# New orders of all engines in the attention stage and the local stage, with key scaling and token shift on GpSimd

### Which function is being tuned?

```python
# attention, eight times:
Q = elu(x @ Wq + bq) + 1;  K = elu(x @ Wk + bk) + 1;  v = x @ Wv + bv
V = Q * sum_s(K * v) / (Q * sum_s(K) + 1e-6)
x = layernorm(gelu(V @ Wo + bo) + x)
x = layernorm(gelu(gelu(x @ Wf1 + bf1) @ Wf2 + bf2) + x)
# local, twice:
h = shift_token(x)            # the upper 64 features come from the token before
q, k, v = split(h @ wqkv)     # 8 heads of 64
q, k = rotary_xpos(l2norm(q) * qs, l2norm(k) * ks)
x = x + local_attention(q, k, v) @ wo
h = layernorm(shift_token(x)) @ w1 + b1
x = x + (a * gelu(g)) @ w2 + b2       # a, g = split(h)
```

### What was edited?

Attention stage: the orders on all four engines are rewritten. The products of q and k get semaphores of their own, the four products of the hidden layer are no longer issued in pairs but one by one between other work, and three of the four second products move to the following step. Each engine does the same operations on the same tiles as before.

Local stage: the query is no longer scaled ahead of its transposition; its norm enters as the scale of the exponential and in the negative maximum. The key is scaled by GpSimd. The shifted tokens of a whole sequence are written by VectorE in two copies, and GpSimd splits each chunk of them in two fp32r parts. GpSimd computes the power for keys and queries in two halves. The second half of the scores, the sums of the output and the residual move to a later chunk, so the pipeline is one chunk deeper on VectorE, and the loops have their last sequence written out.

```diff
 # attention, TensorE: the new order of one step
+            if there[6]: second_product(1, at - 6)
+            if there[4]: transposes(T1, [y1 ...], t1_mm)
+            if there[6]: second_product(2, at - 6)
+            if there[5]: first_product(0)
+            if there[6]: second_product(3, at - 6).then_inc(f2_mm, 1)
+            if there[0]: pe.matmul(bank[:, KB, :], ...); pe.matmul(bank[:, QB, :], ...)
+            if there[5]: first_product(1)
+            if there[7]: transposes(T2, [xn2 ...], u2_mm)
+            if there[3]: pe.matmul(bank[:, F, :], w_o[:, :], qv[:, seq(n, 3), :], ...)
+            if there[5]: first_product(2)
+            if there[4]: transposes(T1, [xn1 ...], u1_mm)
+            if there[5]: first_product(3)
+            if there[6]: transposes(T2, [y2 ...], t2_mm)
+            if there[5]: second_product(0, at - 5)
+            if there[0]: pe.matmul(bank[:, VB, :], ...)
...
 # local, VectorE: taken out
-                    dve.tensor_copy(hs_hi[0:64, p, :], low)
-                    dve.tensor_copy(hs_hi[64:P, p, first:P], high).then_inc(hs_hi_done, 1)
...
-                    dve.tensor_tensor(hs_lo[0:64, p, :], low, hs_hi[0:64, p, :].bitcast(F32), ALU.subtract)
-                    dve.tensor_tensor(hs_lo[64:P, p, first:P], high, hs_hi[64:P, p, first:P].bitcast(F32), ALU.subtract).then_inc(hs_done, 1)
...
-                    scaled(0).then_inc(qnq_done, 1)
-                    scaled(1).then_inc(qn_done, 1)
 # local, VectorE: new, once a sequence
+            def shifted_tokens(n):
+                dve.tensor_copy(y[0:64, :], xw[0:64, n, :])
+                dve.tensor_copy(y[64:P, 1:T], xw[64:P, n, 0:T - 1]).then_inc(ys_done, 1)
 # local, VectorE: the new order of one chunk
+                if one: ra = ra + rb                     # then_inc(sm_done)
+                if four: residual of chunk - 4
+                if three: rsum = 1 / psum of chunk - 3
+                if two: masked_max(1, ..., at - 2, ...)
+                if three: on = values of chunk - 3 * rsum
+                if now: rotate(Q, 0); rotate(K, 1); ss = sums of squares
+                if one: masked_max(0, ..., at - 1, ...)
 # local, the norm of the query
+                    dve.scalar_tensor_tensor(out=nmx[:, part], in0=mx[:, part], scalar=-1.0, in1=rs[:, cc, part], op0=ALU.mult, op1=ALU.mult).then_inc(neg_done, 1)
+                        a = act.activation(pb[:, c % 2, h, :], sm[:, h, :], ACT.Exp, bias=nmx[:, h:h + 1], scale=rs[:, cc, h:h + 1],
+                                           accum_out=psum[:, c % 2, h:h + 1])
 # local, GpSimd
+            def shift_in(c, j):
+                cols_of, p = slice(c * P, (c + 1) * P), c % 2
+                pool.wait_ge(v_mm, did(j - 2))
+                pool.tensor_copy(hs_hi[:, p, :], y[:, cols_of]).then_inc(hs_hi_done, 1)
+                pool.wait_ge(hs_hi_done, did(j))
+                pool.tensor_tensor(hs_lo[:, p, :], y[:, cols_of], hs_hi[:, p, :].bitcast(F32), ALU.subtract).then_inc(hs_done, 1)
...
+                    pool.tensor_tensor(kn[:, :].rearrange("p (h d) -> p h d", d=L_DH), ra[:, 1, :].rearrange("p (h d) -> p h d", d=L_DH),
+                                       rs[:, c1, L_HEADS:].unsqueeze(2).broadcast_to([P, L_HEADS, L_DH]), ALU.mult).then_inc(qn_done, 1)
+                    pool.tensor_tensor(rs[:, c1, 0:L_HEADS], ss[:, 0:L_HEADS], mhalf[:, 0:L_HEADS], ALU.pow).then_inc(rs_done, 1)
...
-                    pool.tensor_tensor(rs[:, :], ss[:, :], mhalf[:, :], ALU.pow).then_inc(rs_done, 1)
+                    pool.tensor_tensor(rs[:, c, L_HEADS:], ss[:, L_HEADS:], mhalf[:, 0:L_HEADS], ALU.pow).then_inc(rsk_done, 1)
```

More of the change, by code:

```diff
@@ L281, in step @@
[L281 to L318, removed]
+            there = [has(blk, n, lag) for lag in range(LAST + 1)]
@@ new lines, in step @@
+            if there[6]:
+                second_product(1, at - 6)
+            if there[4]:
+                pe.wait_ge(y1_done, done(at - 4))
+                pe.wait_ge(x1_done, done(at - 5))
+                transposes(T1, [y1[:, c * P:(c + 1) * P] for c in range(C)], t1_mm)
+            if there[6]:
+                second_product(2, at - 6)
+            if there[5]:
+                if isinstance(n, int) and n == 5:
+                    pe.wait_ge(w_f1_split, blk + 1)
+                pe.wait_ge(x1_split, done(at - 5))
+                first_product(0)
@@ new lines, in step @@
+            if there[6]:
+                second_product(3, at - 6).then_inc(f2_mm, 1)
+            if there[0]:
+                if isinstance(n, int) and n == 0:
+                    pe.wait_ge(wa_in, (blk + 1) * 48)
+                x = xw[:, seq(n, 0), :]
+                pe.wait_ge(x_done, at + 1)
+                pe.wait_ge(ek_done, done(at - 1))
+                pe.matmul(bank[:, KB, :], w_qkv[:, 1, :], x, start=True, stop=True).then_inc(k_mm, 1)
+                pe.wait_ge(eq_done, done(at - 1))
+                pe.matmul(bank[:, QB, :], w_qkv[:, 0, :], x, start=True, stop=True).then_inc(q_mm, 1)
@@ new lines, in step @@
+            if there[5]:
+                first_product(1)
+            if there[7]:
+                pe.wait_ge(xn2_done, done(at - 7))
+                transposes(T2, [xn2[:, c, :] for c in range(C)], u2_mm)
+            if there[3]:
+                if isinstance(n, int) and n == 3:
+                    pe.wait_ge(wo_in, (blk + 1) * 16)
+                pe.wait_ge(v_done, done(at - 3))
+                pe.wait_ge(ff_done, done(at - 6))
+                pe.matmul(bank[:, F, :], w_o[:, :], qv[:, seq(n, 3), :], start=True, stop=True).then_inc(o_mm, 1)
@@ new lines, in step @@
+            if there[5]:
+                first_product(2)
+            if there[4]:
+                pe.wait_ge(xn1_done, done(at - 4))
+                transposes(T1, [xn1[:, c, :] for c in range(C)], u1_mm)
+            if there[5]:
+                first_product(3)
+            if there[6]:
+                pe.wait_ge(y2_done, done(at - 6))
+                pe.wait_ge(x_done, at + (B - 6))
+                transposes(T2, [y2[:, c * P:(c + 1) * P] for c in range(C)], t2_mm)
+            if there[5]:
+                if isinstance(n, int) and n == 5:
+                    pe.wait_ge(wf_in, (blk + 1) * 16)
+                if there[3]:
+                    pe.wait_ge(att_done, done(at - 3))
+                else:
+                    pe.wait_ge(ff_done, done(at - 6))
+                second_product(0, at - 5)
@@ L334, in step @@
             at = blk * B + n
[L335 to L358, removed]
@@ L359, in step @@
-            if there[FF]:
-                hidden(range(2, FT))
-            if there[ACTS] or there[Z]:
+            there = [has(blk, n, lag) for lag in range(LAST + 1)]
+            exps = there[1] or there[3]
+            if exps:
                 nc.scalar.preload_act_table_set("natural_log_exp_and_others")
[L363 to L366, removed]
+            if there[1]:
+                b = block_of(blk, n, 1)
+                act.wait_ge(k_mm, done(at - 1))
+                act.wait_ge(k_done, done(at - 2))
@@ new lines, in hidden @@
+            def hidden(tiles_of_hidden):
+                b = block_of(blk, n, 5)
+                for f in tiles_of_hidden:
+                    act.wait_ge(h_mm, part_done(at - 5, f))
+                    act.wait_ge(f2_mm, done(at - 6))
+                    apart(act, g)
+                    act.activation(hid[:, f, :], bank[:, H + f % 2, :], ACT.Gelu_apprx_tanh, bias=col_f1(b, f)).then_inc(h_done, 1)
+            if there[6]:
+                act.wait_ge(f2_mm, done(at - 6))
+                act.wait_ge(y2_done, done(at - 7))
+                apart(act, g)
+                act.activation(ffo[:, :], bank[:, F, :], ACT.Gelu_apprx_tanh, bias=col("bf2", block_of(blk, n, 6))).then_inc(ff_done, 1)
@@ new lines, in step @@
+            if there[5]:
+                hidden(range(2))
+            if there[7]:
+                b = block_of(blk, n, 7)
+                act.wait_ge(u2_mm, done(at - 7))
+                apart(act, g)
+                act.activation(xw[:, seq(n, 7), :], bank[:, T2, :], ACT.Identity, bias=col("ln2_b", b), scale=col("ln2_s", b)).then_inc(x_done, 1)
+            if there[3]:
+                act.wait_ge(o_mm, done(at - 3))
+                act.wait_ge(y1_done, done(at - 4))
+                apart(act, g)
+                act.activation(att[:, :], bank[:, F, :], ACT.Gelu_apprx_tanh, bias=col("bo", block_of(blk, n, 3))).then_inc(att_done, 1)
@@ L387, in _ @@
+            if there[5]:
+                hidden(range(2, FT))
         block_loop(act, step)
@@ L405, in step @@
             at = blk * B + n
[L406 to L414, removed]
-                dve.wait_ge(u1_mm, done(at - LN1 - 1))
-                norm(T1, xn1, 0, xn1_done)
@@ new lines, in step @@
+            if there[2]:
+                j, two = at - 2, bass.ds(seq(n, 2), 1)
+                dve.wait_ge(coef, done(j))
+                apart(dve, g)
```

(162 more changed lines are left out.)

337 lines of the change are left out of this document (156 added, 181 removed).

### What does the profiler show before the change?

One profiled execution on the slowest core, in us unless ns is written; L12 is line 12 of the kernel. 1 busy time (PEld: TensorE's weight loads), 2 busy tenths in 40 slices (PEclk: granted clock), 3 DMA queues, 4 the chain that ended last, 5 costly groups with the idle time before them and its releaser, 6 DMA issues. The chain is left out here.

```text
span 4353.4 us, 93251 instructions
## 1 busy us (share of the span) xinstructions
PE 3593.9 (83%) x25712; PEld 2468.9 (57%) x25713; DVE 3400.2 (78%) x11666; ACT 3009.4 (69%) x6253; POOL 1423.1 (33%) x1501
## 2 busy tenths in 40 slices
PE   7998458289999999999999757787878777878887
PEld 5776358145555555555555446666665566666655
DVE  6887335468888888888888669898987798998966
ACT  2332335389898989989899657777773477777744
POOL 2322430624443344444344332222221222222212
PEclk9999679599999999999999879999999999999998
DMA  0000212100000000000000000000000000000001
GB/s 30 11 10 7 106 57 57 42 3 3 5 7 0 8 1 7 2 6 2 5 5 0 1 22 0 0 0 0 0 0 11 6 1 0 0 0 0 0 0 39
DMA packets 62056, 49.36 MB, mean 11 GB/s; under 512 B 8749, under 2 KB 54770, under 8 KB 61810
## 3 DMA queue, kind: packets, MB, share of 16 engines
q1 hardware_dynamic: 57842, 39.70, 3.0%
q0 software_dynamic: 4096, 8.40, 0.6%
HBM read 30.24 MB, written 17.83 MB: 11 GB/s over the span
## 5 line engine op out<-in xcount | busy, mean ns | idle before, releaser
L293 PE MATMUL bank<-a_hid,a_w_f 128*128 128x512 f32 x1024 | 481.1, 592 | 0.0
L350 ACT ACTIVATE a_hid<-bank,a_cols 128x512 f32<-128x512 f32 x512 | 349.5, 687 | 101.4 <-PE bank L46 99.8
L880 ACT ACTIVATE l_pb<-l_sm,l_nmx 128x128 f32<-128x128 f32 x1024 | 398.2, 391 | 6.4 <-DVE l_nmx L984 3.3
L401 DVE TENSOR_SCALAR a_xn<-bank,a_mv,a_rstd 128x128 f32<-128x128 f32 x1024 | 349.9, 404 | 59.1 <-POOL a_rstd L482 50.8
L1126 POOL TENSOR_TENSOR l_rs<-l_ss,l_mhalf 128x16 f32<-128x16 f32 x128 | 375.2, 2931 | 10.6
L480 POOL TENSOR_SCALAR a_ve<-a_mv 128x4 f32<-128x4 f32 x256 | 58.4, 228 | 935.9 <-DVE a_mv L75 925.5
L1124 POOL TENSOR_SCALAR l_ss<-l_ss 128x16 f32<-128x16 f32 x128 | 32.2, 252 | 1011.0 <-DVE l_ss L1014 1011.0
L745 PE MATMUL bank<-ident_sb,l_qn 128*128 128x128 f32 x1024 | 180.4, 304 | 181.1 <-DVE l_qn L1002 174.2
L44 PE MATMUL bank<-l_w_qkv_lo,l_hs_hi 128*128 128x512 f32 x384 | 205.3, 535 | 110.5 <-DVE l_hs_lo L999 110.5
L70 DVE BATCH_NORM_STATS2 a_st<-bank 128x6 f32<-128x128 f32 x1024 | 224.2, 282 | 67.7 <-issue 37.5
L482 POOL TENSOR_TENSOR a_rstd<-a_ve,a_mhalf 128x4 f32<-128x4 f32 x256 | 265.4, 1037 | 21.3
(11 more groups left out here) (286 smaller groups left out, 11136.4 us busy)
## 6 DMA issues: line engine op xcount, KB each, us to landing
x_sorted<-nr_zeros SPq DMA_DIRECT2D x8, 576.0 KB, 6.6
ex_xin<-x_sorted SPq DMA_DIRECT2D x72, 64.0 KB, 1.8
y_sorted<-ex_yo SPq DMA_DIRECT2D x72, 64.0 KB, 1.6
l_xt<-in_L_attn_hidden_states SPq DMA_DIRECT2D x64, 64.0 KB, 1.8
a_w_f<-in_L_attn_Wf SPq DMA_DIRECT2D x16, 256.0 KB, 2.7
out_x<-n_xn SPq DMA_DIRECT2D x16, 256.0 KB, 2.3
ex_w<-in_L_ffn_W SPq DMA_DIRECT2D x8, 256.0 KB, 4.3
l_w_qkv<-in_L_ffn_wqkv SPq DMA_DIRECT2D x2, 768.0 KB, 4.3
```

The source lines that it names most:

```text
L293: mm = pe.matmul(bank[:, F, :], w_f2[:, f, :], hid[:, f, :], start=(f == 0), stop=(f == FT - 1))
L350: act.activation(hid[:, f, :], bank[:, H + f % 2, :], ACT.Gelu_apprx_tanh, bias=col_f1(in_block[FF], f)).then_inc(h_done, 1)
L401: last = dve.tensor_scalar(dst[:, c, :], tiles(src)[:, c, :], mv[:, i, c, 0:1], rstd[:, i, c:c + 1], ALU.subtract, ALU.mult)
L880: a = act.activation(pb[:, (c + lag) % 2, h, :], sm[:, h, :], ACT.Exp, bias=nmx[:, h:h + 1], accum_out=psum[:, (c + lag) % 2, h:h + 1])
```

### How long did it take before?

| what | us |
|---|---|
| median of three runs | 4351.72 (4350.93 to 4360.17) |
| the profiled execution, its own time | 4355.18 |
| its span in the profile | 4353.4 |
| TensorE busy | 3593.9 (83%) |
| VectorE busy | 3400.2 (78%) |
| ScalarE busy | 3009.4 (69%) |
| GpSimd busy | 1423.1 (33%) |

### What happened to the run time?

Faster: a run takes 8.2% less time than it did.

The changed kernel takes 3994.56 us (3991.41 to 3996.60), against 4351.33 us before: a ratio of 0.9176 (95% interval 0.916 to 0.9191), or 357 us less. The forecast was 4115 us, with a range of 4030 to 4205 us, so the gain is half as large again as the 237 us expected.

A forecast was written before the change was run, and what follows sets the result against it. TensorE was taken to bound the attention (11.75 us a step) and, once VectorE is relieved, the local stage (8.8 us a chunk). 4352 - 58 (attention) - 180 (local stage) = 4114, so 4115 us, range 4030 to 4205 us.

The forecast's parts named there:

- VectorE set the pace of the local stage, and work moved to GpSimd comes off it: Local stage: VectorE falls from some 10.0 to about 7.9 us a chunk; GpSimd takes work and stays under 6.5 us.
- 9.6 us a chunk, as the present stage also loses about 1 us beyond its busiest engine: Local stage: imperfect overlap leaves a chunk at 9.6 us, down from about 11; 1.4 us x 128 chunks = 180 us gained.
- TensorE becomes the limit at 8.8, with ScalarE just behind: Local stage: with VectorE relieved, TensorE limits a chunk at 8.8 us; ScalarE needs some 8.6 us.
- The attention: Attention stage, TensorE-bound: other work behind each hidden product cuts a step from 12.35 to 11.9 us, 58 us over 128 steps.
- The slow side: Local stage: in-order queues hold up a serial chain, 11.4 us a chunk, attention gains nothing, about 4400 us; slower: chance 0.03.

### Why was the prediction right in direction and wrong in size?

**Main cause.** A chunk of the local stage went from 11.1 to 9.1 us, and a kernel with the change of the local stage alone took 4090.84 us, so that stage gave 260 of the 357 us. Three parts of it work together. The first tokens of the next sequence are made ready ahead: this alone, put into the kernel before, gave 109 us. Work leaves VectorE, the fullest engine: put back in the new order, it cost 143 us. And the new orders of TensorE, ScalarE and VectorE turn that room into time: with the same work moved but the old orders, the kernel took 4192.74 us, 198 us more. Neither the moved work nor the new orders gave much without the other. These amounts overlap and can't be added up.

**VectorE set the pace of the local stage, and work moved to GpSimd comes off it: right.** VectorE's busy time went from 10.0 to 8.1 us a chunk (7.9 forecast), and GpSimd carries the rest at 5.3 us (under 6.5 forecast). But this is no gain by itself. With the first tokens made ahead, the kernel before takes 10.24 us a chunk, and the changed kernel with the scalings and splits put back on VectorE 10.25 us: with VectorE full, old and new order come to the same period. With VectorE relieved, the old order takes 10.6 us a chunk: VectorE idles 2.3 us per chunk, 1.6 of them for the square of the query, which ScalarE runs behind four exponentials, and 0.5 for the square of the key. The new order takes 9.1 us.

**"9.6 us a chunk, as the present stage also loses about 1 us beyond its busiest engine": the step that failed.** I took the idle time of the old stage for a loss that in-order engines always have, spread over the chunks, and put 0.8 us of it on top of the new limit. It was not spread. In the old kernel chunks of one sequence followed each other in 10.21 us, and only the first of the next took 13.64 us. VectorE waited 2.6 us at once there (33.8 us in 13 waits, 0.62 us per chunk), because the first split tokens of a sequence were only begun when it started. The change writes these tokens during the last chunk of the sequence before, and the waits of the old kernel show the gap; I did not put the two together. With this early start taken back out of the changed kernel, it took 4135.71 us, 141 us more. The new stage, with ScalarE busy 98% of its 9.06 us, loses 0.16 us a chunk beyond its busiest engine and not 0.8. The missed (9.6 - 9.06) us x 128 chunks = 69 us make up most of the error of 120 us. Of the rest, 38 us are the attention, and some 10 us come from the old period, which I rounded from 11.1 to 11 us.

**"TensorE becomes the limit at 8.8, with ScalarE just behind": wrong engine, and the right height by luck.** TensorE's busy time fell to 8.5 us. Part of the old 8.8 us was the lower clock behind the waits at the sequence starts: with only the first tokens made ahead in the kernel before, its granted clock rose from 0.96 to 1.00 and its busy time fell to 8.4 us a chunk, and with this early start taken out of the changed kernel they were 0.96 and 8.9 us. ScalarE's busy time rose to 8.8 us, with exponentials that now take a scale from a tile, a cost that the forecast left out. It is busy 294.73 of 300 us. With the scale taken out of the exponentials, so that the kernel leaves out the query's norm, it took 3936.94 us, 58 us less, and a chunk 8.67 us.

**The attention: right limit, too small.** TensorE was busy 95% of the time, and the new orders brought it to 99%. I forecast that other work behind each hidden product would fill its idle time. The largest of its waits was another one: 34.0 of 48.5 us in 1000 us stood before a product of q, until ScalarE had read the bank of the step before, and this wait is gone. Which of the moved instructions ended it was not tested. The forecast step was 11.9 us; it is 11.70 us, below even the 11.75 us of busy time that I took for a floor. Busy time in the matmul records shrank to 11.5 us a step, at a granted clock of 1.00 before and 0.99 after; why is not shown. I forecast 58 us; the two kernels that differ only in this stage lie 96 us apart, of which 83 us are the steady steps and most of the rest the filling of the pipeline.

**The slow side** (a serial chain through five engines, 11.4 us a chunk) did not happen in the new order. The nearest to it is the old order with the new load, 10.6 us, where VectorE waits for ScalarE's squares.

### What carries over to other kernels?

Before calling idle time a loss of overlap, look at how often it occurs: a wait counted once per sequence, and not once per chunk, has a cause at the loop's edge and can go as a whole. Taking work from the fullest engine pays only if the next instructions in its order can start earlier; check what they wait for, and where that stands in the order of the engine that makes it. Busy time of TensorE in the records is no floor: here it fell by 0.4 of 8.8 us a chunk when a wait went and the granted clock rose from 0.96 to 1.00.

### What did the runs show of the hardware that was not expected?

**A scale read from a tile lengthens an activation.** Back to back, an exponential with bias and accumulator starts every 0.39 us in the kernel before, and every 0.48 us after the change, when it also takes its scale from a tile. Two timelines of ScalarE, before and then after:

```profile
2704.04 0.40 ACT L880 ACTIVATE l_pb<-l_sm,l_nmx 128x128 f32<-128x128 f32 x1
...
2704.44 0.39 ACT L880 ACTIVATE l_pb<-l_sm,l_nmx 128x128 f32<-128x128 f32 x1
```

```profile
2700.32 0.49 ACT L923 ACTIVATE l_pb<-l_sm,l_nmx,l_rs 128x128 f32<-128x128 f32 x1
...
2700.80 0.49 ACT L923 ACTIVATE l_pb<-l_sm,l_nmx,l_rs 128x128 f32<-128x128 f32 x1
```

At 8 exponentials a chunk that is 0.7 us, on the engine that is now the limit. Folding the query's norm into the exponential is not free; with the scale left out, and the norm with it, the kernel took 58 us less. Without it ScalarE was busy 8.25 us a chunk, with it 8.8 us, so it costs the engine 0.6 us. Against the 8.7 us before the change the busy time rose by only 0.1 us, as the rest of ScalarE's work counts less in the new order; some of its copies overlap there, starting 0.46 to 0.48 us apart at some 0.6 us each. The Trainium skill, page "ScalarE: Activation LUTs", section "What ACT_TABLE_LOAD costs", says that each `[128,1]` pointer operand adds about 93 ns to an activation; the trace agrees, with 0.09 us between the two.

**VectorE and GpSimd hold each other up.** In the attention the new order lets the key's sum on VectorE meet an addition on GpSimd. Timelines of VectorE and of GpSimd in the changed kernel:

```profile
1504.67 1.33 DVE L445 SCALAR_TENSOR_TENSOR a_kk<-a_ex,a_re 128x512 f32<-128x512 f32 x1
```

```profile
1504.18 1.27 POOL L511 TENSOR_TENSOR a_y<-a_ffo,xw_all 128x512 f32<-128x512 f32 x1 [0.83 <-ACT a_ffo L386]
```

The same VectorE operation took 0.69 us in the kernel before, with no GpSimd operation beside it, and the addition 1.27 us. Here it starts 0.49 us into the addition and takes 1.33 us, about the addition's remaining 0.78 us and then most of its own. Its mean over the stage rose from 692 to 1113 ns, that of the addition from 1273 to 1503 ns, and GpSimd's power from 1037 to 1255 ns. What this costs a step was not tested; TensorE, and not VectorE, is the engine that is busy 99% of the time there. The Trainium skill, page "SBUF — State Buffer", section "SBUF: two separate sides", describes a port pair that these two engines take by exclusive lock for a whole instruction, when the VectorE operation reads two inputs from SBUF; the trace agrees, as VectorE's operation waits for the addition, which here takes the same 1.27 us as without it.
